# Layer-norm statistics of a graph network's third attention: taken in the decoder's loop, their roots in the transposes' stage

## What was changed

The statistics of each tile of `HB` are taken by VectorE in the decoder's loop, right behind the store of the tile, and copied to `mv3`. One root over all 20 tiles, one reciprocal and one shift stand at the head of the transposes' stage. The third attention is given the finished scales and leaves out its own statistics, roots and scales. The other two attentions are unchanged.

```diff
@@ -668,7 +668,7 @@
 
         TW = 264
 
-        def attention(Wx, first, nh, dh, split, norm, sgn, scatter, next_bias=None):
+        def attention(Wx, first, nh, dh, split, norm, sgn, scatter, next_bias=None, moments=None):
 
 
 
@@ -686,7 +686,9 @@
             with Phase() as ph:
                 y = ph.sb("y", [P, 4, D], f32)
                 xT = ph.sb("xT", [P, 2, D], f32)
-                if norm:
+                if moments:
+                    sd, nmr = moments
+                elif norm:
                     st, mv = ph.sb("st", [P, 6 * NT], f32), ph.sb("mv", [P, 2 * NT], f32)
                     sd, nmr = ph.sb("sd", [P, NT], f32), ph.sb("nmr", [P, NT], f32)
                 else:
@@ -741,7 +743,10 @@
                         v.tensor_reduce(hmax[:, t:t + 1], psH[u][:, 0:D], AX.X, ALU.max,
                                         apply_absolute_value=True).then_inc(s_out, 1)
 
-                    if norm:
+                    if moments:
+                        for t in range(NT):
+                            result(t)
+                    elif norm:
                         stats(0)
                         stats(1)
                         scales(0)
@@ -771,7 +776,7 @@
                         a.activation(sd[:, some], var, ACT.Sqrt, bias=eps[:, 0:1]).then_inc(s_sd, 1)
 
                     def normal(t):
-                        if t % FIVE == 0:
+                        if t % FIVE == 0 and not moments:
                             a.wait_ge(s_rs, 2 * (t // FIVE) + 2)
                         if t >= 4:
                             a.wait_ge(s_T, t - 3)
@@ -795,11 +800,12 @@
                         a.activation(xT[:, t % 2, :], psT[t % 2][:, :], ACT.Copy).then_inc(s_xT, 1)
 
                     if norm:
-                        roots(0)
+                        if not moments:
+                            roots(0)
                         for i in range(NT + 1):
                             if i < NT:
                                 normal(i)
-                                if i % FIVE == 2 and i // FIVE + 1 < NT // FIVE:
+                                if i % FIVE == 2 and i // FIVE + 1 < NT // FIVE and not moments:
                                     roots(i // FIVE + 1)
                             if i:
                                 turned(i - 1)
@@ -1486,6 +1492,9 @@
         DL = (2 * D, D, P)
         SP = R[:, NT * D:2 * NT * D].bitcast(f16)
         Wx3 = sb("Wx3", [P, D // P, D + 8], f32, first3)
+        st3, ag3 = sb("st3", [P, 3, 6], f32, first3), sb("ag3", [P, 3, 2], f32, first3)
+        mv3 = sb("mv3", [P, NT, 2], f32, first3)
+        sd3, nmr3 = sb("sd3", [P, NT], f32, first3), sb("nmr3", [P, NT], f32, first3)
         sg = Phase()
         sg.__enter__()
         scale_ = sg.sb("scale", [P, 1], f32)
@@ -1928,7 +1937,7 @@
                 ph.sem(n) for n in ("w", "A", "tl", "x", "T", "xT", "0", "h0", "1", "h1", "O", "out", "v", "y"))
             s_xr = [ph.sem(f"xr{u}") for u in range(2)]
             s_b = ph.sem("b")
-            s_w3, s_pr, s_wx = (ph.sem(n) for n in ("w3", "pr", "wx"))
+            s_w3, s_pr, s_wx, s_bn, s_mv, s_cm = (ph.sem(n) for n in ("w3", "pr", "wx", "bn", "mv", "cm"))
             block = ph.enter_context(nc.Block())
 
             @block.sync
@@ -2086,6 +2095,12 @@
                     hold(v, s_y, t + 1)
                     hold(v, s_xr[u], i * 16 + 16)
                     v.scalar_tensor_tensor(HB[:, ds(t * D, D)], y[:, u, :], 0.0, xr[:, u, :], ALU.max, ALU.add).then_inc(s_out, 1)
+                    hold(v, s_out, t + 3)
+                    v.bn_stats(st3[:, u, :], HB[:, ds(t * D, D)]).then_inc(s_bn, 1)
+                    hold(v, s_bn, t + 1)
+                    v.bn_aggr(ag3[:, u, :], st3[:, u, :]).then_inc(s_mv, 1)
+                    hold(v, s_mv, t + 1)
+                    v.tensor_copy(mv3[:, ds(t, 1), :], ag3[:, u:u + 1, :]).then_inc(s_cm, 1)
 
                 ch = Chain(v, s_b)
                 ch(v.tensor_scalar(rdk[:, :], rdeg[:, :], back[1][:, 0:1], None, ALU.mult))
@@ -2116,7 +2131,7 @@
             G4 = 4
             psU = [ph.ps(f"psU{u}", [P, G4 * P], f16) for u in range(4)]
             psL = [ph.ps(f"psL{u}", [P, G4 * P], f16) for u in range(4)]
-            s_t, s_u, s_l, s_m, s_st = (ph.sem(n) for n in ("t", "u", "l", "m", "st"))
+            s_t, s_u, s_l, s_m, s_st, s_sd, s_rs = (ph.sem(n) for n in ("t", "u", "l", "m", "st", "sd", "rs"))
             block = ph.enter_context(nc.Block())
             Cv = C[:, :].rearrange("p (s d) -> p s d", d=NP)
             groups = [(i, j, min(j + G4, NT)) for i in range(NT) for j in range(i, NT, G4)]
@@ -2135,12 +2150,17 @@
 
             @block.vector
             def _(v):
+                v.wait_ge(s_sd, 1)
+                v.reciprocal(sd3[:, :], sd3[:, :]).then_inc(s_rs, 1)
+                v.wait_ge(s_rs, 1)
+                v.scalar_tensor_tensor(nmr3[:, :], mv3[:, :, 0], -1.0, sd3[:, :], ALU.mult, ALU.mult).then_inc(s_rs, 1)
                 for n, (i, j0, j1) in enumerate(groups):
                     v.wait_ge(s_t, n + 1)
                     v.tensor_copy(Cv[:, i, j0 * P:j1 * P], psL[n % 4][:, 0:(j1 - j0) * P]).then_inc(s_l, 1)
 
             @block.scalar
             def _(a):
+                a.activation(sd3[:, :], mv3[:, :, 1], ACT.Sqrt, bias=eps[:, 0:1]).then_inc(s_sd, 1)
                 for n, (i, j0, j1) in enumerate(groups):
                     a.wait_ge(s_t, n + 1)
                     k = 1 if j0 == i else 0
@@ -2161,7 +2181,7 @@
                 sp.wait_ge(s_st, 16)
 
 
-        attention(Wx3, first3, 4, 64, True, True, -1, False)
+        attention(Wx3, first3, 4, 64, True, True, -1, False, moments=(sd3, nmr3))
         with Phase() as ph:
             PAIRS, TB = NT // 2, 4
             xr = ph.sb("xr", [P, NT * D], f32)
```

## The computation

```python
def _layernorm(x, axis=-1, eps=1e-05):
    m = jnp.mean(x, axis=axis, keepdims=True)
    v = jnp.var(x, axis=axis, keepdims=True)
    return (x - m) / jnp.sqrt(v + eps)
...
for dw, db in ((dw0, db0), (dw1, db1), (dw2, db2)):      # the decoder, in the third block
    h = jax.nn.relu(h @ dw + db)
...
x = x + _L2_gnn_ref(h, ...)
h = jnp.maximum(_layernorm(x, axis=-1), 0.0)
x = x + _L3_gnn_ref(h, edge_index, L3_gnn_W, L3_gnn_a)
...
h = x @ Wh                                               # head by head, in the fourth block
```

## The kernel as it stood

| what | value |
|---|---|
| time, median of 3 runs | 2088.42 us (2086.89 to 2089.89) |
| profiled execution, its own time | 2085.56 us |
| its span | 2083.8 us |
| PE busy | 1690.7 us, 81% |
| DVE busy | 1561.6 us, 75% |
| ACT busy | 1345.5 us, 65% |
| decoder's last tile written to `HB` | starts at 1690.87 us, takes 0.43 |
| transposes' stage, copies of ScalarE | 1692.8 to 1717.0 us, without a gap |
| attention's first stage, TensorE idle before it | 6.6 us, to 1723.20 |
| spacing of the tiles there, once steady | 1.11 us |
| its first product (4 matmuls), and a later one | 2.13 us and 1.06 us |
| one `bn_stats`, one `bn_aggr`, one root of five tiles | 0.41, 0.16, 0.30 us |

### One profiled run, no edit

The page is one execution under the profiler, slowest core; times in us unless marked ns, Lnnn a source line. Parts: engine busy times, 40 slices in busy tenths (PEclk is TensorE's granted clock), DMA queues, the critical chain, the costliest instruction groups (busy, mean ns, idle before and its releaser), DMA issues. The chain is left out here.

```text
span 2083.8 us, 62466 instructions
## 1 busy us (share of the span) xinstructions
PE 1690.7 (81%) x21608; PEld 1337.5 (64%) x21608; DVE 1561.6 (75%) x3518; ACT 1345.5 (65%) x2207; POOL 279.2 (13%) x446
## 2 busy tenths in 40 slices
PE   3988873899989739998992799998989985688883
PEld 1222222888989528898891577775548973688883
DVE  6999988899999889999997522222333257899996
ACT  0257546999999569999994622221113365899986
POOL 2555510566600000000000000000000000000000
PEclk9999997999999969999996999999999997799997
DMA  2000000001100000100101200000010010000002
GB/s 74 17 2 2 2 1 27 28 28 41 40 29 28 1 30 28 41 32 35 40 16 55 94 2 0 0 0 8 0 36 24 20 59 14 14 21 22 21 22 101
DMA packets 34806, 54.83 MB, mean 26 GB/s; under 512 B 10708, under 2 KB 26256, under 8 KB 34448
## 3 DMA queue, kind: packets, MB, share of 16 engines
q1 hardware_dynamic: 30992, 51.59, 7.5%
q0 software_dynamic: 3584, 0.06, 0.1%
HBM read 43.14 MB, written 8.49 MB: 25 GB/s over the span
## 5 line engine op out<-in xcount | busy, mean ns | idle before, releaser
L1106 ACT ACTIVATE Rm<-rows,cB 128x1280 bf16<-128x1280 f32 (+3 forms) x816 | 847.2, 1132 | 32.5 <-DVE Mn L1141 19.3
L1243 PE MATMUL ps<-R,M 128*128 128x132 f16 (+1 forms) x8640 | 684.5, 221 | 117.3 <-DVE Mn L1141 62.8
L1243 PEld LDWEIGHTS ps<-R,M 128*128 128x128 f16 x8640 | 545.6, 97 | 141.4 <-DVE M L1151 51.7
L1151 DVE TENSOR_TENSOR M<-Rm,C 128x1280 f16<-128x1280 bf16 (+3 forms) x816 | 528.4, 674 | 37.2 <-ACT Rm L1106 27.0
L1236 PE MATMUL ps<-HB,C 128*128 128x66 f16 x6400 | 304.1, 194 | 60.5 <-DVEq L1132 60.5
L1236 PEld LDWEIGHTS ps<-HB,C 128*128 128x128 f16 x6400 | 258.9, 98 | 60.7 <-DVEq L1132 60.7
L642 PE MATMUL acc<-ohc,ohl 128*128 128x500 f16 x806 | 216.2, 380 | 42.3 <-DVE ohl L596 33.4
L1154 DVE SCALAR_TENSOR_TENSOR M<-rows,cN,C 128x1280 f16<-128x1280 f32 (+1 forms) x144 | 217.2, 1509 | 0.0
L593 DVE TENSOR_SCALAR ohc<-cells,near 128x1000 f16<-128x1000 f16 x403 | 196.5, 488 | 17.1 <-PE acc L642 10.5
L642 PEld LDWEIGHTS acc<-ohc,ohl 128*128 128x128 f16 x806 | 52.9, 97 | 198.1 <-DVE ohl L596 161.9
L431 POOL DMA_INDIRECT wd<-wv,wi x112 | 135.2, 1207 | 151.3 <-issue 106.9
(11 more groups left out here) (296 smaller groups left out, 2257.5 us busy)
## 6 DMA issues: line engine op xcount, KB each, us to landing
rows<-rowd SPq DMA_DIRECT2D x32, 640.0 KB, 3.9
rows<-rowd SPq DMA_DIRECT2D x16, 320.0 KB, 3.4
xd<-R SPq DMA_DIRECT2D x4, 640.0 KB, 2.9
xr<-xd SPq DMA_DIRECT2D x20, 128.0 KB, 2.0
xd<-HB SPq DMA_DIRECT2D x1, 2560.0 KB
xr<-xd SPq DMA_DIRECT2D x5, 512.0 KB, 7.0
R<-in_x SPq DMA_DIRECT2D x1, 2432.0 KB
xr<-in_x SPq DMA_DIRECT2D x19, 128.0 KB, 2.0
```

What stands on the lines that cost most here:

```text
L1106: a.activation(Rm[:, s % SG, 0:wide(p)], rows[:, p % 2, 0:wide(p)], ACT.Relu, bias=cB[:, ds(h + s * nh, 1)]).then_inc(s_R, 1)
L1151: v.tensor_tensor(M[:, u, 0:wide(p)], Rm[:, u, 0:wide(p)], Cs, ALU.min).then_inc(s_M if s in ONE else s_cut, 1)
L1243: m = pe.matmul(region(p % 2, r), lhsT, rhs, start=split and opens and r % 3 == 0, stop=True, skip_group_check=True)
```

## A guess before measuring

TensorE was taken to bound the decoder's loop, VectorE's statistics and scales the third attention's start. Removing 8.5 us and adding 1.5 gave 7.0 us faster: 2081.5 us, range 2079.0 to 2084.4.

## Measured

About level: a run takes 0.18% less time than it did.

The kernel after took 2084.21 us (median of 20 runs, 2082.39 to 2087.26), the one before 2088.3 us (median of 20): a ratio of 0.9982 with a 95% interval of 0.9976 to 0.9988, which is 3.8 us faster (2.5 to 5.0); the two medians lie 4.1 apart. The time is inside the forecast's range, near its slow end. The gain is 0.18%, just short of the 0.2% that was forecast to be passed, and little more than half of the 7.0 us.

The account below looks back on a forecast made before the run.

Parts of the forecast that it names:

- the 0.2% that was forecast to be passed: Whole kernel: a gain of over 0.2% was given a chance of 0.83, within 0.2% 0.13, slower 0.04.
- the 7.0 us: Whole kernel: forecast net gain, 8.5 us removed at the third attention's start less 1.5 us added in decoder and transposes.
- ScalarE would begin with the attention's block: Third attention's start: with the scales ready, ScalarE does not wait for VectorE's statistics; 4.6 us gained.
- TensorE would then keep its full clock: Third attention's start: about 2 us idle instead of 6.6 keeps the granted clock at 1.00; 1.2 us gained.
- the later batches' statistics cost nothing more: Third attention's first stage: the second and third batches' statistics and the slow start go away; 2.7 us gained.
- the chain in the loop: Decoder's loop: stats, aggregate and tiny copy with their gaps take about 1.4 us, inside VectorE's 3.72 us idle a tile.
- The strongest way to a slower kernel: Decoder's loop: a chain of 4.5 us pushes TensorE by 0.8 us for 18 tiles, 14 us in all; time 2096.
- the chain of the last tile: Decoder's end: nothing covers the statistics behind the last tile, so the end moves 1.3 us.
- VectorE starts about 0.3 late and has that much slack; I charge 0.2.: Transposes' head: VectorE's late start is matched by its slack; 0.2 us is charged as added cost.
- never pauses: Transposes: after its first copy, which waited for TensorE, ScalarE was claimed to run on without waiting.
- stays the bound: Transposes: ScalarE was claimed to go on limiting the stage, with the root (0.30 us) fitting before its first copy.

## Afterwards

### Why only a little more than half of the forecast gain came

The main cause of the gain is what was forecast: the attention's first stage no longer waits for its statistics and is 7.0 us shorter (34.0 to 27.0, from the last copy of the transposes to the last maximum). The main cause of the shortfall is one small instruction: the shift of all 20 tiles (minus the mean, times the scale), placed at the head of the transposes' stage, was held for 3.83 us by a GpSimd copy of 128x5120 that was already running. With this copy started behind the shift, the shift took 0.18 us and the kernel 2095.84 us instead of 2099.95 (both carry range checks in the first 300 us, which cost some 15 us).

The forecast, point by point:

- That ScalarE would begin with the attention's block and gain 4.6 us held. From the start of VectorE's last copy in the transposes to the first normalised tile it is 1.1 us instead of 5.7. The first tile still starts only 0.1 us earlier in the execution (1722.45 against 1722.55), since the attention's block itself came 4.5 us later.
- That TensorE would then keep its full clock and the later batches' statistics cost nothing more, for another 3.9 us (1.2 and 2.7), was too large: 2.4 came, the 7.0 less the 4.6. The pause ahead of the attention did shrink to 2 us, but the granted clock still fell to 0.50 after a first stretch at 1.00, and its mean was 0.72 in the three microseconds from 1723.50. In the trace with GpSimd's copy behind the shift it stayed at 1.00 there, and the stage was 1.7 us shorter: from the first normalised tile to the last maximum it took 24.2 us against 28.2 in the kernel before, 4.0 less where 3.9 were forecast. So the sizes were right for a clock that stays up, and the condition failed.
- That the chain in the loop, "about 1.4 us", lies inside VectorE's idle time held: it takes 1.3 us from the end of the store, VectorE is still idle for 2.4 us a tile, and the loop keeps its 116.8 us. The strongest way to a slower kernel, a chain of 4.5 us, did not come about.
- That the chain of the last tile "moves" the decoder's end by 1.3 us held: it moved by 1.2. What it drew after it was missed: TensorE's pause before the transposes grew from 2.2 to 3.5 us and the clock was at 0.50 from the stage's first microseconds. With the decoder's statistics alone added to the kernel before, the transposes took 27.2 us instead of 25.3.
- "VectorE starts about 0.3 late and has that much slack; I charge 0.2." This is the step that failed, and with it that ScalarE "never pauses" and "stays the bound". The shift was priced by its row in the attention (0.17 us), where GpSimd was idle. In the new place GpSimd's copy starts with the stage and reads SBUF for 4.45 us. VectorE's first copy came 3.7 us behind the first that ScalarE made, the four PSUM buffers that TensorE fills for it were full, ScalarE waited 3.0 us for TensorE in all, and the stage was 3.0 us longer.

That the copy is the cause, and not the DMA that runs beside it or the strided read of the mean, is shown from three sides (all with the range checks): with the copy moved the shift falls to 0.18 us; with the DMA moved instead it stays at 3.83; and in the kernel before, an unrelated instruction of two contiguous operands put at this place took 3.82 us and ended 0.03 us behind the copy.

The Trainium skill, "SBUF — State Buffer", section "Who interferes with whom", states this as a rule: VectorE's second SBUF read port is GpSimd's own, and the one that comes second waits for the whole instruction of the first. By that rule a VectorE instruction with two inputs in SBUF waits for a running GpSimd instruction that reads SBUF, and one with a single input outside the two-port modes does not. The traces agree: the shift and the unrelated instruction have two inputs in SBUF and waited, while beside the same copy the reciprocal took 0.28 us and, in the kernel before and with the copy moved, VectorE's copies out of PSUM took 0.42 us, both as they do without it. No run here has the two the other way round, with a GpSimd copy that meets a long VectorE instruction with two inputs.

What it comes to: 1.2 for the chain behind the last tile and 3.0 in the transposes against 7.0 in the attention, 2.8 us of gain in the two profiled executions, and 0.7 more in stages that the change does not touch; the 20 runs say 3.8 (2.5 to 5.0). Of the 3.0 about 1.5 are the held shift, by the run with the copy moved, and the rest is put down to the lower clock and the 0.3 us by which VectorE starts later anyway. With the copy moved the whole stretch, from the decoder's last store to the stage behind the attention's first one, is 56.0 us, 3.2 less than with the copy in place and 6.0 less than in the kernel before, so with it most of what was missing of the 7.0 came back: 1.5 us in the transposes and 1.7 in the attention. What stays open is how the clock chose its moments. All five traces with a pause of 3.5 us before the transposes show 0.50 in the first microseconds behind it. Of the three with 2.2 us, two stayed at 1.00 and one (the kernel before with one instruction more) fell a microsecond into the stage, before TensorE had to stop. And that TensorE's pause in the transposes is what brings the clock down in the attention is not shown: it rests on three traces with it and one without, and those three traces with 2.2 us show that one and the same pause is followed by either clock with no earlier pause to explain it. So the 1.5 us in the transposes belong to the held shift, and whether the 1.7 in the attention do is open: the stages are known from one trace of each kernel, though the medians of the two differ by 4.1 us.

### What to carry to other kernels

Before moving a small VectorE instruction to another stage, look at what GpSimd does there: if it has two inputs in SBUF and GpSimd is reading SBUF, its price was the rest of the GpSimd instruction in all four traces here, 3.8 us for 0.18 us of work. Ordering costs nothing here: let the long GpSimd copy wait for the small instruction. And work that ends a stage in the open should be priced twice, by its own time and by what the longer pause does to TensorE's clock behind it.

### What the runs showed of the hardware that was not expected

- A VectorE instruction of 20 columns and two inputs in SBUF took 0.18 us alone and 3.82 or 3.83 beside a GpSimd copy, in four traces, and each time it ended 0.03 or 0.04 us behind the copy.
- Keeping the two apart is enough. With GpSimd's copy started behind VectorE's instruction, the copy kept its 4.45 us and VectorE's copies out of PSUM their 0.42.
- A pause of TensorE of 2 us can be followed by the lower clock: at the attention's start the mean granted clock was 0.72 in the changed kernel (three microseconds), 0.62 in the changed kernel with range checks (four), and 1.00 in the same with GpSimd's copy moved, with 1.9 us of idle time ahead of TensorE's first instruction in each.
